# Residuals on GpSimd, a router that reads residual rows, and one choice for all node tiles

### What is the reference?

```python
x = x + relu(gnn(layernorm(x)))            # the residual rows, called x1 in the kernel
xn = layernorm(x)                          # N = 3125 rows of D = 256
# inside the expert layer, which normalizes its input again (eps = 1e-5)
logits = xt @ Wr + br                      # xt = xn, Wr is [256, 8]
top_p, top_idx = jax.lax.top_k(softmax(logits), 2)
weights = top_p / top_p.sum(axis=-1, keepdims=True)
xe = layernorm(xt) * ln_g[e] + ln_b[e]     # then W1, gelu, W2 of the chosen experts
```

### Which lines change?

TensorE transposes the residual rows `acc` in place of `xn`, and the product takes `wr_c`, the router's matrix less the mean of each of its columns; the logits are then scaled by `rstd[:, 0]`. ScalarE normalizes a group one group later than it copies the transposed tiles. GpSimd makes the residuals of groups 1 to 4 in two operations (maximum, then add), and the five small constants that VectorE made. The logits and the choice are made once for all 25 tiles.

```diff
@@ GpSimd
+                    pool.tensor_scalar(valid[:], iota_col[:], float(N), None, ALU.is_lt).then_inc(iotas_ready, 1)
+                    pool.tensor_scalar(far[:], iota_col[:], float(N), FAR, ALU.is_ge, ALU.mult).then_inc(iotas_ready, 1)
...
+                    for g in range(1, NG):
+                        nodes = acc[:, g * TG:(g + 1) * TG, :]
+                        pool.wait_ge(x_in_loaded[g % 2], 16 * ((g - 1) // 2) + (32 if g == NG - 1 else 16))
+                        pool.wait_ge(x1_ready, g)
+                        pool.tensor_scalar(nodes, nodes, 0.0, None, ALU.max).then_inc(relu_made, 1)
+                        pool.wait_ge(relu_made, g)
+                        pool.tensor_tensor(nodes, nodes, x_in[:, g % 2, :, :], ALU.add).then_inc(x1_ready, 1)
@@ ScalarE
-                    root(0)
                     for g in range(NG):
-                        act.wait_ge(shift_ready, g + 1)
-                        wait_from_first(act, xn_stored[g % 2], 16 * (g // 2))
-                        normalize(g, 0)
-                        for t in range(1, TG):
-                            normalize(g, t)
-                            keep(g, t - 1)
-                            if t == TG - 2 and g + 1 < NG:
-                                root(g + 1)
-                        keep(g, TG - 1)
+                        for t in range(TG):
+                            keep(g, t)
+                            if g > 0:
+                                normalize(g - 1, t)
+                            if t == TG - 2:
+                                root(g)
+                    for t in range(TG):
+                        normalize(NG - 1, t)
@@ TensorE
                     def turn(n):
-                        pe.wait_ge(xn_ready, n + 1)
+                        pe.wait_ge(x1_ready, n // TG + 1)
...
-                            mm = pe.transpose(p_turn[n % 2][:, c * P:(c + 1) * P],
-                                              xn[:, n // TG % 2, n % TG, c * P:(c + 1) * P], ident[:])
+                            mm = pe.transpose(p_turn[n % 2][:, c * P:(c + 1) * P], acc[:, n, c * P:(c + 1) * P], ident[:])
...
+                    for c in range(KC):
+                        mm = pe.matmul(p_colsum[:, 0:NX], ones[:], wr[:, c, :], start=(c == 0), stop=(c == KC - 1))
+                    mm.then_inc(colsum_made, 1)
                     turn(0)
...
+                            mm = pe.matmul(p_logit[:, n * NX:(n + 1) * NX], x1_t[:, n % 4, c * P:(c + 1) * P],
+                                           wr_c[:, c, :], start=(c == 0), stop=(c == KC - 1))
@@ VectorE
+                    def center_router():
+                        dve.wait_ge(colsum_made, 1)
+                        V.scalar_tensor_tensor(wr_c[:], p_colsum[:, 0:NX].unsqueeze(1).to_broadcast([P, KC, NX]), -1.0 / D, wr[:],
+                                               ALU.mult, ALU.add).then_inc(wr_ready, 1)
...
-                    residual(0)
+                    first_residual()
+                    center_router()
                     moments(0)
                     for g in range(NG):
-                        if g + 1 < NG:
-                            residual(g + 1)
                         roots(g)
                         if g + 1 < NG:
                             moments(g + 1)
 
-                    dve.wait_ge(iotas_ready, 5)
-                    logits_of(0, 0, EARLY_T)
-                    link(dve, choose(0, EARLY_T))
-                    logits_of(1, EARLY_T, NT)
-                    choose(EARLY_T, NT).then_inc(chosen_ready, 1)
+                    dve.wait_ge(iotas_ready, 10)
+                    all_logits()
+                    choose().then_inc(chosen_ready, 1)
```

More of the change, by code:

```diff
@@ L902, in build @@
             xn = arr("xn", [2, TG, D])
-            xn_t = arr("xn_t", [4, D])
+            x1_t, wr_c = arr("x1_t", [4, D]), arr("wr_c", [KC, NX])
             stats, mv = arr("stats4", [TG, 6]), arr("mv4", [2, TG, 2])
-            var_eps, std, rstd = (arr(n, [2, 2, TG]) for n in ("var_eps4", "std4", "rstd4"))
-            shift, stretch = arr("shift", [2, TG]), arr("stretch", [NT])
+            var_eps, std = (arr(n, [2, 2, TG]) for n in ("var_eps4", "std4"))
+            shift, rstd = arr("shift", [2, TG]), arr("rstd4", [2, NT])
             iota_e, iota_slot, trash = arr("iota_e", [NX]), arr("iota_slot", [ST]), arr("trash", [1])
@@ L934, in build @@
             p_turn = [ps(f"p_turn4{k}", s4) for k in range(2)]
-            p_logit = [ps(f"p_logit{k}", s4) for k in range(2)]
+            p_logit, p_colsum = ps("p_logit", s4), ps("p_colsum", s4)
+            colsum_made, wr_ready, relu_made = sem("colsum_made"), sem("wr_ready"), sem("relu_made")
             p_later, p_tot, p_slot = ps("p_later", s4), ps("p_tot", s4), ps("p_slot", s4)
@@ L944, in build @@
             tile_hots, row_hots, token_hots, hots_used = sem("tile_hots"), sem("row_hots"), sem("token_hots"), sem("hots_used")
-            EARLY_T = (NG - 1) * TG
             with nc.Block() as block:
@@ L988, in _ @@
                                        base=0, pattern=[[-1, P]], channel_multiplier=1).then_inc(iotas_ready, 1)
+                    pool.tensor_scalar(valid[:], iota_col[:], float(N), None, ALU.is_lt).then_inc(iotas_ready, 1)
+                    pool.tensor_scalar(far[:], iota_col[:], float(N), FAR, ALU.is_ge, ALU.mult).then_inc(iotas_ready, 1)
+                    pool.tensor_scalar(tok_c[:], iota_col[:], 1.0 - HALF_N, None, ALU.add).then_inc(iotas_ready, 1)
+                    pool.memset(not_first[:, :, 1:NT], 1.0).then_inc(iotas_ready, 1)
+                    pool.memset(not_first[:, :, 0:1], 0.0).then_inc(iotas_ready, 1)
+                    for g in range(1, NG):
[5 more added lines that the diff above has]
+                        pool.tensor_tensor(nodes, nodes, x_in[:, g % 2, :, :], ALU.add).then_inc(x1_ready, 1)
                 @block.scalar
@@ L992, in normalize @@
                     def normalize(g, t):
-                        nc.scalar.activation(xn[:, g % 2, t, :], acc[:, g * TG + t, :], ACT.Identity,
-                                             bias=shift[:, g % 2, t:t + 1], scale=rstd[:, g % 2, 1, t:t + 1]).then_inc(xn_ready, 1)
+                        n = g * TG + t
+                        if t == 0:
+                            act.wait_ge(shift_ready, g + 1)
+                            wait_from_first(act, xn_stored[g % 2], 16 * (g // 2))
+                        nc.scalar.activation(xn[:, g % 2, t, :], acc[:, n, :], ACT.Identity,
+                                             bias=shift[:, g % 2, t:t + 1], scale=rstd[:, 1, n:n + 1]).then_inc(xn_ready, 1)
                     def keep(g, t):
@@ L999, in keep @@
                         wait_from_first(act, tile_logit, n - 3)
-                        nc.scalar.activation(xn_t[:, n % 4, :], p_turn[n % 2][:, 0:D], ACT.Copy).then_inc(kept, 1)
+                        nc.scalar.activation(x1_t[:, n % 4, :], p_turn[n % 2][:, 0:D], ACT.Copy).then_inc(kept, 1)
                     def root(g):
@@ L1042, in _ @@
                             turn(n + 1)
+                        if n == 0:
+                            pe.wait_ge(wr_ready, 1)
                         pe.wait_ge(kept, n + 1)
-                        bank, at = divmod(n, EARLY_T)
                         for c in range(KC):
-                            mm = pe.matmul(p_logit[bank][:, at * NX:(at + 1) * NX], xn_t[:, n % 4, c * P:(c + 1) * P],
-                                           wr[:, c, :], start=(c == 0), stop=(c == KC - 1))
+                            mm = pe.matmul(p_logit[:, n * NX:(n + 1) * NX], x1_t[:, n % 4, c * P:(c + 1) * P],
+                                           wr_c[:, c, :], start=(c == 0), stop=(c == KC - 1))
                         mm.then_inc(tile_logit, 1)
@@ L1068, in _, with first_residual @@
                     BIG = 12582912.0
[L1070 to L1077, removed]
+                    def first_residual():
+                        nodes = acc[:, 0:TG, :]
+                        dve.wait_ge(x_first_loaded, 16)
+                        V.scalar_tensor_tensor(nodes, nodes, 0.0, x_first[:], ALU.max, ALU.add).then_inc(x1_ready, 1)
                     def moments(g):
@@ L1092, in roots @@
                         h = g % 2
+                        now = rstd[:, :, g * TG:(g + 1) * TG]
                         dve.wait_ge(root_ready, g + 1)
@@ L1095, in roots @@
                             dve.wait_ge(xn_ready, TG * (g - 1))
-                        link(dve, V.reciprocal(rstd[:, h, :, :], std[:, h, :, :]))
-                        link(dve, V.tensor_tensor(rstd[:, h, :, :], rstd[:, h, :, :], var_eps[:, h, :, :], ALU.mult))
-                        link(dve, V.tensor_tensor(std[:, h, :, :], std[:, h, :, :], rstd[:, h, :, :], ALU.add))
+                        link(dve, V.reciprocal(now, std[:, h, :, :]))
+                        link(dve, V.tensor_tensor(now, now, var_eps[:, h, :, :], ALU.mult))
@@ L1099, in roots @@
```

(19 more changed lines are left out.)

### Where does the old version spend its time?

One profiled execution on the slowest core, in us unless ns is written; L12 is line 12 of the kernel. 1 busy time (PEld: TensorE's weight loads), 2 busy tenths in 40 slices (PEclk: granted clock), 3 DMA queues, 4 the chain that ended last, 5 costly groups with the idle time before them and its releaser, 6 DMA issues. The chain is left out here.

```text
span 1074.2 us, 21276 instructions
## 1 busy us (share of the span) xinstructions
PE 841.3 (78%) x5567; PEld 567.8 (53%) x5567; DVE 694.3 (65%) x1842; ACT 406.3 (38%) x1099; POOL 529.5 (49%) x555
## 2 busy tenths in 40 slices
PE   5999986767666676666666674927999997999994
PEld 2444434544344443443443343916878785877882
DVE  4886836776666666667766557684666664666662
ACT  4444431121122112212210001645767674776762
POOL 2200007777777777777777772002444443444442
PEclk9999998985777666777778767557999998999997
DMA  7754454455554545555453335602223331323331
GB/s 224 271 188 177 184 183 134 147 143 148 151 155 143 156 146 152 145 154 152 148 147 107 104 108 173 202 10 67 49 50 49 50 52 32 53 48 51 49 51 20
DMA packets 71835, 128.15 MB, mean 119 GB/s; under 512 B 14262, under 2 KB 46798, under 8 KB 71598
## 3 DMA queue, kind: packets, MB, share of 16 engines
q0 software_dynamic: 29520, 66.19, 25.4%
q1 hardware_dynamic: 27534, 42.96, 11.4%
q10 hardware_dynamic: 14672, 17.63, 5.3%
HBM read 86.80 MB, written 39.94 MB: 118 GB/s over the span
## 5 line engine op out<-in xcount | busy, mean ns | idle before, releaser
L784 POOL DMA_INDIRECT gathered<-y_table,row_idx x391 | 371.0, 949 | 247.5 <-POOLq L232 128.6
L839 PE MATMUL p_sum<-gathered,hot_w 128*128 x830 | 322.7, 536 | 152.1 <-SPq L775 143.7
L839 PEld LDWEIGHTS p_sum<-gathered,hot_w 128*128 128x128 f32 x830 | 195.9, 260 | 274.5 <-issue 246.5
L863 DVE TENSOR_TENSOR acc<-p_sum,acc 128x256 f32 x415 | 176.0, 424 | 166.2 <-PE p_sum L839 159.5
L1355 PE MATMUL p_h<-xe_h,w1h 128*128 128x128 f16 x896 | 175.9, 221 | 9.9 <-issue 6.8
L1355 PE MATMUL p_h<-xe_l,w1h 128*128 128x128 f16 x896 | 175.9, 221 | 0.0
L1355 PE MATMUL p_h<-xe_h,w1l 128*128 128x128 f16 x896 | 175.9, 221 | 0.0
L1366 PE MATMUL p_y<-w,h_h 128*128 x448 | 172.2, 385 | 2.7 <-DVE h_l L1430 2.7
L1264 POOL DMA_INDIRECT rows<-xn_table,read_now x56 | 55.1, 984 | 231.3 <-DMA out<-y,add_now 112.2
L1316 ACT ACTIVATE h<-p_h,params 128x128 f32<-128x128 f32 x448 | 128.2, 369 | 97.8 <-PE p_h L1355 97.8
L849 DVE TENSOR_SCALAR hot_w<-iota_row,dst_rel,weight 128x128 f32<-128x128 f32 x415 | 151.5, 366 | 2.8 <-PEq L232 2.8
(11 more groups left out here) (236 smaller groups left out, 938.0 us busy)
## 6 DMA issues: line engine op xcount, KB each, us to landing
y_table<-ystage SPq DMA_DIRECT2D x48, 512.0 KB, 2.6
x_first<-in_L_ffn_W ACTq DMA_DIRECT2D x64, 256.0 KB, 3.0
gathered<-y_table,row_idx POOLq DMA_INDIRECT x391, 2.8
out<-acc SPq DMA_DIRECT2D x5, 640.0 KB
xn_table<-xn SPq DMA_DIRECT2D x5, 640.0 KB, 3.6
wg<-in_L_gnn_W SPq DMA_DIRECT2D x8, 256.0 KB, 6.4
x_in<-in_x SPq DMA_DIRECT2D x3, 640.0 KB, 4.7
w1h<-in_x SPq DMA_DIRECT2D x1, 1280.0 KB
```

The source lines that it names most:

```text
L784: pool.indirect_dma_start(out=gathered[:, (t + 1) % RING, :], out_offset=None, in_=y_table[:, :], in_offset=bass.IndirectOffsetOnAxis(ap=r ...
L839: pe.matmul(p_sum[p % SUMS][:, 0:D], hot_w[:, p % HOTS, :], gathered[:, ds(need[p % UNROLL] % RING, 1), :].rearrange("p a d -> p (a d)"), ...
L863: V.tensor_tensor(here, p_sum[p % SUMS][:, 0:D], here, ALU.add).then_inc(added, 1)
```

### What were the times without the change?

| | us |
|---|---|
| median of three runs | 1077.19 (1077.15 to 1078.45) |
| profiled execution, its own time | 1075.94 |
| span of its profile | 1074.2 |
| edge sums end, the stage begins | 656.9 |
| TensorE's first transpose of the stage | 665.5 |
| TensorE's last router product ends | 697.4 |
| first slot's rows are asked for | 723.6 |

### Did it help?

The edit cost 0.75% of the run time.

| | before | changed |
|---|---|---|
| median, us | 1076.63 (1075.31 to 1078.45, 7 runs) | 1083.57 (1082.26 to 1087.58, 7 runs) |
| profiled execution, its own time / span | 1075.94 / 1074.2 | 1083.39 / 1081.7 |
| the stage begins | 656.9 | 657.7 |
| TensorE's first transpose, after the stage began | 8.6 | 1.6 |
| TensorE's last router product ends, after the stage began | 40.5 | 45.4 |

The changed kernel takes 1.0075 of the time of before, 95% interval 1.006 to 1.009: 8 us slower (the two medians differ by 6.9 us, the two profiled executions by 7.5). The stage grew by 7.6 us (74.3 - 66.7), so it holds the loss. It grew although TensorE began 7 us sooner.

A forecast was written before the change was run, and what follows sets the result against it. The prediction took VectorE, then TensorE, to bound the stretch from last edge sum to router's choice. A 6.4 us gain from TensorE's earlier end less 2.6 us for the longer choice gave -3.8 us: 1073.4 us, between 1070.9 and 1076.8.

The forecast's parts named there:

- TensorE's end 6.4 us earlier: In the stage before the router's choice, 20 tiles at 1.17 us plus a 0.9 tail end at 691, not 697.4.
- TensorE can start once the first residual exists, at 658.6: At the stage's front, TensorE turns its first tile at about 658.6, where it waited 7.5 us after that residual began.
- GpSimd needs 5 us a group, so it keeps ahead of TensorE's 5.85: Residuals of later groups: maximum and add together take 5 us on GpSimd, between 4 and 6.4, just under TensorE's 5.85.
- The x rows are there near 661.6, group 1 is ready at 666.6: GpSimd's first residual: x rows asked for at 656.9 arrive near 661.6; 5 us later, at 666.6, group 1 is ready.
- VectorE and GpSimd run side by side: During the residuals, the sum charged nothing for sharing; only the slower case named it, with 8 us a group on GpSimd.
- strongest way to slower: GpSimd needs 8 us a group, or the last x load waits behind a store: 1081.9 us; slower by over 0.2%: 0.10.
- The single choice costs 2.6 us: Behind TensorE's end, choosing all 25 tiles at once takes 6.7 us instead of 4.1, a loss of 2.6 us.
- The other way, TensorE's clock stays up for the first tiles: At TensorE's first tiles, the clock might stay up, worth a microsecond or two; no separate chance given.

### Why was the prediction wrong?

The forecast was 1073.4 us, 3.8 us faster, with TensorE's end 6.4 us earlier and 2.6 given back by the choice; measured were 8 us slower, ratio 1.0075, with TensorE's end 4.9 us later. The main cause is the move of four residuals to GpSimd. It cost the stage 14.0 us: with only these residuals put back on VectorE, the stage took 60.3 us where the changed kernel took 74.3 and the kernel before 66.7. That kernel took 0.9974 of the time of before, and so gained less than the 6.4 us of its stage; GpSimd's gathers in the stage before it took some 3 us longer. Some 5.0 of the 14.0 are VectorE's small operations held up by GpSimd's: they went when the mean, the variance and the root were kept in PSUM. The other 9.0 are GpSimd's own pace and its late start: 7.2 of them went when, beside that, GpSimd's maximum was left out and it had only the add to do, and 1.8 more with VectorE in its place. The two overlap, so this split holds in the order in which they were taken away.

- **TensorE can start once the first residual exists, at 658.6.** Right. It started 1.6 us after the stage began where it had started after 8.6, and with the residuals on VectorE it ended after 31.4 us where it had ended after 40.5, a gain of 9.1 us.
- **GpSimd needs 5 us a group, so it keeps ahead of TensorE's 5.85.** Wrong, and the first step that failed. It was scaled from a copy of one tile, and put at most 2.1 us on the maximum. The maximum took 3.44 us and the add 2.89, 6.3 together and 6.6 from one group to the next (8.3 before the last group, with 1.9 us of waiting for x in it). The estimate's own upper bound, 6.4, is above 5.85: it said already that GpSimd might set the pace, and the sum went by a value near the middle. With the mean, the variance and the root in PSUM, leaving the maximum out (2.9 us a group in place of 6.6) moved TensorE's end forward from 40.3 to 33.3 us after the start.
- **The x rows are there near 661.6, group 1 is ready at 666.6.** Late. The rows came 5.7 us after their request and not 4.7, and with the slower GpSimd group 1 was ready at 669.8; TensorE stood idle for 5.0 us.
- **VectorE and GpSimd run side by side.** Wrong too, and the second step that failed: the sum had no term for it, and only the strongest way to slower named sharing. VectorE's operations on five and ten columns, 0.17 us each, took 1.06 to 3.36 us in eight cases in which they began beside one of GpSimd's operations, 17.7 us more in all. Since ScalarE had the normalization or the square root that needs their result ahead of the next copy for TensorE, TensorE stood for 7.0 us. With the mean, variance, root and first reciprocal in PSUM, none of these operations took two inputs from SBUF and the two of kind TENSOR_SCALAR (a tensor with a constant) took none, all ran in 0.16 to 0.23 us beside GpSimd, and the kernel took 1.0022 of the time of before in place of 1.0075. With the residuals on VectorE and the same two operations on GpSimd for nobody's use, it took 1.0098. The Trainium skill, "SBUF — State Buffer", section "Who interferes with whom", says that VectorE and GpSimd share one pair of SBUF ports, for which an operation of VectorE with two SBUF inputs competes with one of GpSimd that reads SBUF, and one in a mode that uses both ports with any of GpSimd's, and that the first to issue holds it for a whole instruction. The trace agrees for the operations with two inputs, the product and the shift, which waited; two that waited, the scaling and the variance with eps added, have one SBUF input, and the trace doesn't show an operation's mode. Statistics and reciprocals beside GpSimd kept their 411 and 216 ns. On the whole instruction the trace differs a little: seven of the eight ended within 0.04 us of GpSimd's operation, and the first 0.4 us before its recorded end.
- **The single choice costs 2.6 us.** As forecast: 6.8 us behind TensorE's end where it was 4.1. But with the residuals on VectorE, splitting it again gave nothing (0.9973 against 0.9974), because VectorE is then busy with moments until 27.6 us after the start.
- **The strongest way to slower, 1081.9 us.** It named 8 us a group, by the add or by sharing with VectorE. The time came near, 1083.57, in part by luck: GpSimd took 6.6 us a group and not 8, by the maximum rather than the add, and what sharing held up was VectorE and through it TensorE. The other half, the last load of x behind a store of normalized rows, showed in part: the load was issued 0.2 us after the residual that frees its buffer, but its rows came 8.2 us after that, where the first came 5.7 us after their request, and GpSimd stood 1.9 us for them. A store of normalized rows had been issued 0.4 us ahead of it; that this store delayed the rows is not shown, as no run leaves it out.
- **The other way, TensorE's clock stays up for the first tiles.** It hardly did: the granted clock was 1.00 from 657.7 to 659.3, while TensorE had only four small products, then 0.55 until 662.0, and 0.50 behind that. That is worth some 0.3 us, an estimate from these two levels.

The sum from the measured terms: 9.1 us gained by the early start, 2.7 given back by the choice, 14.0 by GpSimd, makes 7.6 us slower, as the stage grew. These terms are differences between the stages of three kernels, so they must add up; what the experiments show is the size of each.

### What carries over to other kernels?

Before work goes from VectorE to GpSimd, cost it from a row of the same kind of operation, and compare the upper bound, not the middle, with the pace of the engine that it feeds. Then look for the small operations of VectorE that will run beside it: those with two SBUF inputs waited here for GpSimd's operation to end, and so did those that combine one SBUF tensor with a constant. VectorE lost 17.7 us to this, where the four moved residuals had taken 5.9 us of it. Where both must run together, inputs in PSUM took the blocking away in this kernel, with operations of 0.16 to 0.23 us.

### What did the runs show of the hardware?

- GpSimd's maximum of one input against a constant took 3.44 us for 1,280 fp32 columns (2.7 ns each), and its add of two inputs 2.89 us (2.3 ns each): the operation with one input was the slower. The add of a tensor to itself took 2.32. The Trainium skill, "GPSIMD Engine Reference", section "3.1 Elementwise — side-by-side cycle accounting", has 4497 ns for an add of 2,048 columns, 2.2 ns each; this trace's 2.3 agrees with it.
- A small operation of VectorE with two SBUF inputs that a maximum of GpSimd's held up was let go 0.4 us before that maximum's recorded end, in all four cases (one in the changed kernel, three where GpSimd worked for nobody's use). Operations on one tensor and a constant that a maximum held up, and all small ones that an add held up, ended within 0.05 us of GpSimd's. What makes the difference, no run shows.
- The blocking goes both ways. GpSimd's selection over 128 columns took 1.20 us beside VectorE's residual and 0.28 us without it, and a maximum that GpSimd began 0.05 us after a residual of VectorE's took 4.75 us in place of 3.44.
- A reciprocal, and the statistics over 256 columns, were not held up.
- GpSimd's 391 gathers of the stage before took 956 and 958 ns each in the two kernels whose GpSimd had no work on 1,280 columns in this stage but did make VectorE's small constants, and 948 to 950 in the other five. That is 2.7 to 3.5 us of a kernel, for gathers whose code was not touched; the cause was not looked for.
